# Holding GpSimd's scatters of routed rows to signals of the shared expert's matmuls

## The diff under test

GpSimd gets more waits; no operation is added, removed or moved. Ahead of the scatters of each batch but the first of a layer, it waits for the first signal of TensorE's shared-expert part that opens the next batch. After the fourth scatter of each half it waits for a signal of a later part: the part after that one in the first half, the third after it in the second (parts 3 and 6 for the first batch). In the expert stage, after each scatter that no bias addition follows, it waits until TensorE has finished the first matmuls of the tile three further on.

```diff
+            def let_through(L, n, half):
+
+                b, kind, k = part_of(n)
+                r = L * BATCHES + b
+                if kind == "up":
+                    pool.wait_ge((s.h1_ready, s.h3_ready)[half], 4 * r + k + 1)
+                else:
+                    pool.wait_ge(s.y_ready, PAIRS * r + 2 * k + half + 1)
+
             def scatter(r, k):
-                b = r % BATCHES
+                L, b = divmod(r, BATCHES)
                 xs = m.xs[b % XS]
+                n = FIRST[b + 1]
                 if b >= 2 and k == 0:
                     pool.wait_ge(s.y_added, PAIRS * (r - 1))
                 for i in range(NT):
...
                     if b >= 2 and i % 4 == 3:
                         add_bias((b - 2, 2 * k + i // 4, 0))
+                    if i == 3:
+                        if b == 0:
+                            let_through(L, (3, 6)[k], k)
+                        else:
+                            let_through(L, n + (1, 3)[k], k)
...
                     pool.wait_ge(s.slots_ready, r + 1)
+                    if b:
+                        let_through(L, FIRST[b + 1], 0)
                     apart(pool, s.passed)
                     scatter(r, 0)
...
                     if i < len(BIAS_PARTS):
                         last = add_bias(BIAS_PARTS[i])
+                    else:
+                        pool.wait_ge(s.rh_ready, min(t + 4, TILES * (L + 1)))
```

## The computation

```python
x = x + 0.5 * _L0_ffn_ref(_layernorm(x), ...)
x = x + _L0_attn_ref(_layernorm(x), ...)
x = x + 0.5 * _L0_ffn_ref(_layernorm(x), ...)

# _L0_ffn_ref
weights, idx = _gate(xf, gate_w, gate_b)
combine = (jax.nn.one_hot(idx, E) * weights[..., None]).sum(1)
h1 = jnp.einsum('td,edi->tei', xf, We1) + be1
h3 = jnp.einsum('td,edi->tei', xf, We3) + be3
yo = jnp.einsum('tei,eid->ted', jax.nn.silu(h1) * h3, We2) + be2
y = jnp.einsum('te,ted->td', combine, yo)
z = jax.nn.silu(xf @ ws1 + bs1) * (xf @ ws3 + bs3) @ ws2 + bs2   # the shared expert
return y + z
```

## Baseline

| | us |
|---|---|
| median of 3 runs | 1379.71 |
| lowest and highest | 1378.53, 1380.12 |
| the profiled execution, its own time | 1377.35 |
| its span in the profile | 1375.6 |

### One profiled run, no edit

The page is one execution under the profiler, slowest core; times in us unless marked ns, Lnnn a source line. Parts: engine busy times, 40 slices in busy tenths (PEclk is TensorE's granted clock), DMA queues, the critical chain, the costliest instruction groups (busy, mean ns, idle before and its releaser), DMA issues.

```text
span 1375.6 us, 27088 instructions
## 1 busy us (share of the span) xinstructions
PE 1227.8 (89%) x7150; PEld 986.9 (72%) x7150; DVE 952.5 (69%) x3310; ACT 676.1 (49%) x1466; POOL 697.8 (51%) x848
## 2 busy tenths in 40 slices
PE   3998999999999968999999988999999999999920
PEld 3566665799999957777777875766665999999810
DVE  4685867478898766667666665676674677797666
ACT  3344441577777724334444433543522777777600
POOL 2457777488887530000000000577675788886600
PEclk9997999999999998999999998997999999999965
DMA  9622226556555532121111000122226555555398
GB/s 364 198 72 86 82 91 149 160 159 163 158 161 149 154 113 79 61 62 61 39 52 37 14 0 10 62 91 88 80 98 157 152 160 161 160 160 150 97 369 364
DMA packets 92938, 172.78 MB, mean 126 GB/s; under 512 B 17368, under 2 KB 60141, under 8 KB 91507
## 3 DMA queue, kind: packets, MB, share of 16 engines
q1 hardware_dynamic: 63318, 92.98, 23.5%
q0 software_dynamic: 26016, 67.81, 13.9%
q10 hardware_dynamic: 3456, 10.25, 1.9%
HBM read 88.51 MB, written 86.39 MB: 127 GB/s over the span
## 4 chain that ended last, share of the span: by engine, by line
PE 67%; DVE 13%; ACT 6%; DMA 5%; issue 4%; POOL 4%; SPq 0%; DVEq 0%; ACTq 0%; POOLq 0%
PE bank L576 19%; PE bank L586 9%; PE bank L444 7%; PE bank L460 5%; PE bank L567 5%; PE bank L620 4%; PE bank L609 4%; PE bank L421 3%; PE bank L683 3%; DMA w<-routed_rows 3%; POOL expert_rows L1388 3%; PE bank L588 2%; ACT rows L748 2%; PE bank L633 1%; ACT xn L853 1%
## 5 line engine op out<-in xcount | busy, mean ns | idle before, releaser
L1416 POOL DMA_INDIRECT routed_rows<-xn,rdest x286 | 282.9, 989 | 113.7 <-DVE rw L1213 60.7
L576 PE MATMUL bank<-rows,att 128*128 128x128 f32 x2288 | 306.3, 278 | 0.0
L576 PEld LDWEIGHTS bank<-rows,att 128*128 128x128 f32 x2288 | 282.2, 194 | 0.5
L1388 POOL DMA_INDIRECT expert_rows<-rows,slots x192 | 187.0, 974 | 140.3 <-DVE slots L1005 76.1
L841 ACT COPY att<-w 128x512 f32 x286 | 176.8, 618 | 18.9 <-issue 9.0
L1224 DVE SCALAR_TENSOR_TENSOR rows<-bank,tile_b,att 128x128 f32<-128x128 f32 x286 | 100.3, 351 | 107.6 <-ACT att L846 102.9
L586 PE MATMUL bank<-w,rows 128*128 x572 | 170.9, 381 | 0.0
L840 ACT COPY rows<-bank 128x256 f32<-128x256 f32 x286 | 106.4, 372 | 98.3 <-PE bank L567 97.3
L1375 POOL TENSOR_TENSOR rstd<-ve,minus_half 128x8 f32<-128x8 f32 x8 | 13.1, 1640 | 255.5 <-DVE ve L965 255.5
L1235 DVE TENSOR_SCALAR xn<-bank,rw 128x256 f32<-128x256 f32 x286 | 135.7, 475 | 0.3 <-PE bank L588 0.3
L460 PE MATMUL bank<-ws,work 128*128 128x256 f32 x512 | 130.7, 401 | 3.3 <-DVE work L1135 2.1
(11 more groups left out here) (184 smaller groups left out, 2244.1 us busy)
## 6 DMA issues: line engine op xcount, KB each, us to landing
rows<-expert_rows SPq DMA_DIRECT2D x286, 130.5 KB
rows<-routed_rows SPq DMA_DIRECT2D x32, 512.0 KB, 4.3
w<-routed_rows SPq DMA_DIRECT2D x10, 1024.0 KB, 20.4
out<-xres ACTq DMA_DIRECT2D x16, 512.0 KB, 7.2
xres<-in_x SPq DMA_DIRECT2D x7, 1024.0 KB, 9.0
rows<-routed_rows SPq DMA_DIRECT2D x6, 1024.0 KB, 18.6
expert_rows<-pad SPq DMA_DIRECT2D x47, 130.5 KB, 7.3
routed_rows<-xn,rdest POOLq DMA_INDIRECT x286
```

What stands on the lines that cost most here:

```text
L576: last = nc.tensor.matmul(rh_ps[t % RB][:, n * P:(n + 1) * P], m.rw13[:, t % RB, c * C + n * INTER:c * C + (n + 1) * INTER], m.rT[:, t % R ...
L1388: nc.gpsimd.indirect_dma_start(out=d.xg, out_offset=bass.IndirectOffsetOnAxis(ap=m.slots[:, b % XS, k, i:i + 1], axis=0), in_=xs[:, i, :], ...
L1416: nc.gpsimd.indirect_dma_start(out=d.yt, out_offset=bass.IndirectOffsetOnAxis(ap=m.rdest[:, n:n + 1], axis=0), in_=m.ry[:, n, :], in_offse ...
```

## A guess before measuring

Closely linked TensorE, VectorE and ScalarE bound routing, then GpSimd's unbroken scatters from batch 5 on. Delays of 1.6 us (first layer) and 1.0 us (second) sum to +2.6 us, giving 1382.3 us, range 1376.5 to 1389.5 us.

## On the chip

New time over old: 1.0072, so slower.

| | before | changed |
|---|---|---|
| median of 15 runs each, us | 1379.31 | 1391.16 |
| lowest and highest, us | 1375.12, 1380.98 | 1379.26, 1396.00 |
| the profiled execution, its own time, us | 1377.35 | 1387.65 |
| its span, us | 1375.6 | 1385.9 |

The ratio is 1.0072, with a 95% interval from 1.0051 to 1.0094: the change makes the kernel slower, by about 10 us. The times also spread further than before: 16.7 us between the lowest and the highest instead of 5.9.

The account below looks back on a forecast made before the run.

Parts of the forecast that it names:

- the wait amid batch 3's first half binds: Routing, after batch 3's fourth scatter: GpSimd waits from 136.5 us for h1, ready near 140; the rest slips some 3.4 us.
- most other waits cost nothing: Routing and expert stages: most new waits ask for signals given before GpSimd gets there or before the next scatter's own.
- The chain from the landing to the ranks: First layer: batch 6's normalising starts at 159.3 instead of 155.9 us; choosing and batch 5's ranks move about 1.6 us.
- Both terms of the sum: Delay of 1.6 us in the first layer plus 1.0 us taken for the second: +2.6 us.
- a return of TensorE's slow pace after a longer pause: TensorE's longer pause brings its slow pace back for a batch: the only much slower case, no size given.
- The way to end faster: Routing: spaced scatters spare TensorE's shared matmuls, VectorE chooses earlier, one stall ahead of ranks shrinks per layer; about 1374 us; faster 0.16.

## Review

### Why the direction was right and the size was not

**The main cause.** The kernel became slower by 0.72% (0.51% to 0.94%), about 10 us, because GpSimd is held amid the scatters of batch 3, for 3.74 us in the first layer and 3.96 us in the second, so that these land later. ScalarE's normalising of batch 6 waits for that landing (6.34 us in the first layer instead of 2.34), the exponentials of batch 5 stand behind it in ScalarE's order, VectorE's choice follows them, and TensorE waits for the choice: its pause ahead of the ranks of batch 5 grows from 0.30 to 2.77 us in the first layer and from 0.29 to 2.21 us in the second. In the profiled execution the first of these longer pauses is followed by a batch in which the granted clock falls to a mean of 0.73, the second isn't. With the waits amid batch 3's scatters and ahead of and amid batch 4's taken out and the other 114 of 124 left in, the kernel took 1380.00 us, 1.0008 times the kernel before (0.9994 to 1.0022).

**That the wait amid batch 3's first half binds: right.** The prediction said that GpSimd arrives just as the up part whose h1 it wants begins, and that the rest of the batch slips by some 3.4 us. GpSimd arrived at 139.33 us, the part began at 139.25 us, and the idle time was 3.74 us, against 0.16 us at that place before. This wait alone, put into the kernel before in both layers, made it take 1387.58 us, a ratio of 1.0052 (1.0033 to 1.0072).

**That most other waits cost nothing: right, with a hidden part.** Those of batches 0 to 2 and 5 to 7, the one ahead of batch 3 and those of the expert stage together cost nothing that can be measured, as the run at 1.0008 shows. Some of them do hold GpSimd. In the second layer one amid batch 0 holds it for 4.06 us, but GpSimd then has another 8.25 us to wait for batch 1's slots (11.99 us before), and TensorE's ranks of batch 1 come 33.7 us after those of batch 0, as before. In the expert stages 44 scatters are released last by the new wait's signal, after at most 0.7 us; at such places the kernel before waited just as long, 0.67 to 0.69 us, for VectorE. What the prediction did not see is that the waits amid batch 3's second half and ahead of batch 4 are free only because the earlier one has already made GpSimd late. With the earlier wait out, they held it for 2.16 and 1.79 us in the first layer, and the kernel still took 1384.21 us, 1.0034 times the kernel before (1.0016 to 1.0052).

**The chain from the landing to the ranks: right in its links, too small in its size.** The prediction had 1.6 us reach the ranks of batch 5 in the first layer and took 1.0 us for the second. It was 2.5 and 1.9 us: from the ranks of batch 4 to those of batch 5 TensorE took 22.46 us against 19.99, and 21.89 against 19.98. The landing was forecast 3.4 us later; counted from the ranks of batch 4, the normalising began 4.1 us later (5.96 us behind them against 1.82). What the prediction took off behind that, 1.8 us that ScalarE's and VectorE's order already hid, was about right: VectorE's first step after the exponentials came 4.6 us later on the profile's time, of which 2.4 us were there before the wait, so 2.2 us. By TensorE's pause, 2.77 against 0.30 us, the delay is 2.5 us. For the second layer the prediction took 1.0 us without working it out; there the normalising began 5.42 us behind the ranks of batch 4 against 1.25, as much later as in the first. Both terms of the sum were too small.

**The step that failed: TensorE's clock was left out of the sum.** The prediction named a return of TensorE's slow pace after a longer pause as the one case in which the kernel gets much slower, and gave it no term in the sum. In the changed kernel's profile the pause of 2.77 us was followed by a batch of 31.3 us at a mean granted clock of 0.73, against 25.3 us at 1.00 before: 6.0 us, more than twice the delay that caused it. Of the clock's two levels, 1.2 and 2.4 GHz, the gate's matmuls show the lower one, with 1.72 us for eight against 0.96 us. The test that isolates it kept the late choice and only gave TensorE three matmuls of no use, 2.82 us, to do while it waited: both batches then ran at 1.00 and the kernel took 1383.82 us, 1.0024 times the kernel before (1.0013 to 1.0036). So of the loss of 0.72% about 0.24%, 3.3 us (1.8 to 5.0), is the delay, near the 2.6 us of the forecast, and the other 0.48%, 6.6 us, is the clock, about the price of one slow batch in a run. The interval of the delay holds both the forecast and the 4.4 us by which the two pauses grew in the profile, so the nearness of 2.6 to 3.3 us proves little. The pattern was to be read in the kernel before, in the pause ahead of the ranks of batch 3 and the stretch behind it:

```profile
122.75 0.24 PE L479 MATMUL bank<-sel,before 128*128 128x144 bf16 x1 [3.66 <-DVE sel L1071]
```

```profile
122.75:154.06 31.31, 31.31 (x113) 22.25 (x114) 20.05 (x70) 12.03 (x24) 22.53 (x25) 0.73 0.23 82
931.30:962.60 31.30, 31.30 (x114) 22.07 (x115) 20.30 (x70) 12.03 (x24) 23.33 (x26) 0.73 0.24 84
```

The pause of 3.66 us is followed by a batch of 31.3 us at 0.73, and so is the one of 3.57 us in the second layer.

The Trainium skill, "TensorE: Matmul & The Clock Gate", "Part 1: The HAM clock gate", says that the array's clock is at half rate by default, that activity releases it and idle time brings it back, and that how many matmuls run slowly varies from run to run for one kernel. What this case shows fits: a pause of 2.77 us was followed by the slow batch, and the changed kernel's times spread from 1379.26 to 1396.00 us, where those of the kernel with the pause filled spread from 1380.38 to 1386.86. There is one profile of each kernel, so that the slow batches come and go from run to run is read from the times and not seen.

**The chances and the range.** The forecast, 1382.3 us, counted the delay alone and lay just within 0.2% of the kernel before, to which the prediction gave its largest chance, 0.44; slower by more than that, which came, had 0.40. The median lies 1.7 us above the upper end of 1389.5 us. The kernel before stood at 1379.71 us for the prediction and at 1379.31 us beside the result; as ratios, the range ended at 1.0071 and 1.0072 was measured, so the outcome lies at the very edge of the range, which the sum of the delays alone is far from reaching. With a pause that grows to between 2 and 3 us, in a kernel where 3.6 us is followed by a slow batch twice, the clock belonged into the sum with its price of 6 us and a chance for each layer, not into the tail of the range.

**The way to end faster: nothing of it was seen.** The prediction held that the shared expert's matmuls lose time to the dense scatters, and that spacing these lets VectorE choose earlier, so that the pauses ahead of the ranks shrink. No such loss is in the kernel before: at a granted clock of 1.00 a matmul of an up part took 0.593 us in the median both from 877.6 to 884.1 us, where GpSimd stood idle, and from 892.1 to 895.2 us, amid its scatters. The pause ahead of batch 3's ranks stayed at 3.54 and 3.58 us (3.66 and 3.57 before).

### What to carry to other kernels

Before making an engine with work off the critical path wait, follow what its work releases: here a hold of 3.7 us between two scatters came back through a buffer's reuse, and through the order of another engine's program, as a pause of TensorE. Price a new pause of TensorE by what the same trace shows behind its other pauses; here the slow clock afterwards cost 6.0 us where the pause had grown by 2.5 us. And where several waits follow one another on one engine, the first one hides the next, so that each must be judged with the others out.

### What the runs showed of the hardware

A pause of TensorE between 2.0 and 3.1 us was sometimes followed by a slow stretch and sometimes not. Of the pauses ahead of the ranks of batch 5, 2.77 and 3.06 us were, by a batch at 0.73; 2.21 and 2.43 us were not. Of the pauses in the batch after them, 2.90 and 2.81 us (with only the wait amid batch 3's first half taken out) were followed by stretches of about 10.7 us at 0.84 and 0.86, and so was one of 2.02 us (with the waits of batches 3 and 4 taken out), at 0.84; those of 2.08 and 2.23 us in the kernel before were followed by none. So the length of the pause alone does not decide it. The pauses ahead of batch 3's ranks, 3.4 us and more, were followed by a batch of about 31.3 us at 0.73 in all six profiles and both layers. What decides it in between stays open. In the run with three matmuls in the pause, whose results nobody uses, the clock was 1.00 behind them in both layers of the profiled execution.
